# First expert's weights split by GpSimd and transfers; constants and first x on ScalarE's queue; the root with operands in PSUM

## The edit

1. The first expert goes the way of the others: high part by a converting transfer, negation on GpSimd, raw matrix added by a transfer. ScalarE and VectorE no longer split it. Its second matrix is requested only when the second pair's transposed x has landed (`s_xt[1]`). The code from expert 1 on differs only in its counts.
2. `sort_c` is issued by ScalarE's queue instead of SyncE's, and so is x of the first two pairs.
3. In the root, `eps`, `var`, `by_var`, `cubic`, `by_half` and the product `by_guess` lie in PSUM, in the bank of `ps_yt`. No operation of it reads two tensors from SBUF. `by_var` is computed twice, once into each memory, so there is one small operation more in a step.

```diff
-            pool.wait_ge(s_sort_c, 16)
-            pool.dma_start(wi_rows(wi_raw[:]), wi_of(slice(0, 1))).then_inc(s_raw_wi, 16)
-            load_gb(slice(0, 1), 0)
-            pool.dma_start(wo_rows(wo_raw[:]), wo_of(slice(0, 1))).then_inc(s_raw_wo, 16)
-            pool.wait_ge(s_first_lo, 1)
-            tell(0, s_wi_split)
-            pool.wait_ge(s_first_lo, 2)
-            pool.wait_ge(s_gb, 32)
-            tell(1, s_wo_split)
+            first = slice(0, 1)
+            pool.wait_ge(s_sort_c, 16)
+            pool.dma_start(wi_rows(place(wi_sb, 0, 0)), wi_of(first)).then_inc(s_wi_hi, 16)
+            pool.dma_start(wi_rows(wi_raw[:]), wi_of(first)).then_inc(s_raw_wi, 16)
+            pool.wait_ge(s_wi_hi, 16)
+            negate(wi_sb, 0, 1)
+            pool.wait_ge(s_raw_wi, 16)
+            pool.dma_start(place(wi_sb, 0, 1), wi_raw[:], accum_op=ALU.add).then_inc(s_wi_sum, 16)
+            pool.wait_ge(s_xt[1], 32)
+            pool.dma_start(wo_rows(place(wo_sb, 0, 0)), wo_of(first)).then_inc(s_wo_hi, 16)
+            pool.dma_start(wo_rows(wo_raw[:]), wo_of(first)).then_inc(s_raw_wo, 16)
+            load_gb(first, 0)
+            pool.wait_ge(s_wi_sum, 16)
+            tell(0, s_wi_split)
+            pool.wait_ge(s_wo_hi, 16)
+            negate(wo_sb, 0, 2)
+            pool.wait_ge(s_raw_wo, 16)
+            pool.dma_start(place(wo_sb, 0, 1), wo_raw[:], accum_op=ALU.add).then_inc(s_wo_sum, 16)
+            pool.wait_ge(s_wo_sum, 16)
+            pool.wait_ge(s_gb, 32)
+            tell(1, s_wo_split)
...
         @block.sync
-            sp.dma_start(sort_sb[:], sort_c).then_inc(s_sort_c, 16)
-            load(0, 0)
-            load(0, 1)
+            load(0, 0, x_elsewhere=True)
+            load(0, 1, x_elsewhere=True)
...
         @block.scalar
+            act.dma_start(sort_sb[:], sort_c).then_inc(s_sort_c, 16)
...
+            act.wait_ge(s_idx, 1)
+            for n in range(2):
+                load_x(act, neighbours(act, n * PER_PAIR + IN_SEQ, [NSEQ - 1] * 2), n)
...
-            first_high(wi_raw, place(wi_sb, 0, 0), s_raw_wi)
-            first_high(wo_raw, place(wo_sb, 0, 0), s_raw_wo)
...
         @block.vector
-            for n, (raw, tile) in enumerate(((wi_raw, wi_sb), (wo_raw, wo_sb))):
-                dve.wait_ge(s_first_hi, n + 1)
-                nc.vector.tensor_tensor(place(tile, 0, 1), raw[:], place(tile, 0, 0), ALU.subtract)\
-                    .then_inc(s_first_lo, 1)
...
+        root = ps_yt[:, D:D + 12].rearrange("p (n two) -> p n two", two=2)
+        eps, var, by_guess, by_var, cubic, by_half = [root[:, n, :] for n in range(6)]
...
-                linked(nc.vector.tensor_tensor(square[:, 0, :], guess[:, 0, :], guess[:, 0, :], ALU.mult))
+                linked(nc.vector.tensor_tensor(by_guess, guess[:, 0, :], var, ALU.mult))
                 wait_linked()
-                linked(nc.vector.tensor_tensor(by_var[:], square[:, 0, :], var[:], ALU.mult))
+                nc.vector.tensor_tensor(by_var, by_guess, guess[:, 0, :], ALU.mult)
+                linked(nc.vector.tensor_tensor(by_var_sb[:], by_guess, guess[:, 0, :], ALU.mult))
...
-                linked(nc.vector.scalar_tensor_tensor(cubic[:], by_var[:], -10.0 / 3.0 * ROOT_GUESS ** 2,
-                                                      by_var[:], ALU.add, ALU.mult))
+                linked(nc.vector.scalar_tensor_tensor(cubic, by_var, -10.0 / 3.0 * ROOT_GUESS ** 2,
+                                                      by_var_sb[:], ALU.add, ALU.mult))
...
-                linked(nc.vector.tensor_tensor(square[:, 1, :], guess[:, 1, :], guess[:, 1, :], ALU.mult))
+                linked(nc.vector.tensor_tensor(by_guess, guess[:, 1, :], var, ALU.mult))
                 wait_linked()
-                linked(nc.vector.scalar_tensor_tensor(by_half[:], square[:, 1, :], -0.5, var[:], ALU.mult, ALU.mult))
+                linked(nc.vector.scalar_tensor_tensor(by_half, by_guess, -0.5, guess[:, 1, :], ALU.mult, ALU.mult))
```

More of the change, by code:

```diff
@@ L198, in bass_adapter_moe @@
         mv = sb("mv", [P, 2, 2])
-        var = sb("var", [P, 2])
-        eps = sb("eps", [P, 2])
         zero = sb("zero", [1, 1])
@@ L207, in bass_adapter_moe @@
         guess = sb("guess", [P, 3, 2])
[L208 to L211, removed]
+        by_var_sb = sb("by_var_sb", [P, 2])
         ps_wi = psum("ps_wi", [P, NHALF, BANK])
@@ L273, in bass_adapter_moe @@
         s_gb = sem("s_gb")
-        s_first_hi = sem("s_first_hi")
-        s_first_lo = sem("s_first_lo")
         s_negated = sem("s_negated")
@@ L364, in store, with load_x @@
                           o_sb[SEQ * s:SEQ * s + SEQ, k, :]).then_inc(s_out[k], 16)
+        def load_x(eng, seqs, k):
+            for s in range(2):
+                eng.dma_start(x_sb[SEQ * s:SEQ * s + SEQ, k, :], x[ds(seqs[s], 1)].rearrange("o s d -> (o s) d"))\
+                    .then_inc(s_x[k], 16)
         def iterations(eng, step, first, last, turns):
@@ L383, in _, with load @@
             sp.dma_start(ids_i[:], ids).then_inc(s_ids, 16)
-            sp.dma_start(sort_sb[:], sort_c).then_inc(s_sort_c, 16)
             sp.dma_start(small_sb[:], small).then_inc(s_small, 16)
-            def load(u, k):
+            def load(u, k, x_elsewhere=False):
                 *seqs, dom0, dom1 = neighbours(sp, (u * RING + k) * PER_PAIR + IN_SEQ, [NSEQ - 1] * 2 + [NDT - 1] * 2)
@@ L396, in load @@
                         .then_inc(s_dw[k], 16)
-                for s in range(2):
-                    sp.dma_start(x_sb[SEQ * s:SEQ * s + SEQ, k, :], x[ds(seqs[s], 1)].rearrange("o s d -> (o s) d"))\
-                        .then_inc(s_x[k], 16)
+                if not x_elsewhere:
+                    load_x(sp, seqs, k)
             sp.wait_ge(s_idx, 1)
-            load(0, 0)
-            load(0, 1)
+            load(0, 0, x_elsewhere=True)
+            load(0, 1, x_elsewhere=True)
             load(0, 2)
@@ L440, in _, with negate @@
             nc.gpsimd.memset(zero[:], 0.0).then_inc(s_zeroed, 1)
-            pool.wait_ge(s_sort_c, 16)
-            pool.dma_start(wi_rows(wi_raw[:]), wi_of(slice(0, 1))).then_inc(s_raw_wi, 16)
-            load_gb(slice(0, 1), 0)
-            pool.dma_start(wo_rows(wo_raw[:]), wo_of(slice(0, 1))).then_inc(s_raw_wo, 16)
-            pool.wait_ge(s_first_lo, 1)
-            tell(0, s_wi_split)
-            pool.wait_ge(s_first_lo, 2)
+            def negate(tile, r, n):
+                nc.gpsimd.tensor_scalar(place(tile, r, 1), place(tile, r, 0).bitcast(F32), -1.0, 1.0,
+                                        ALU.mult, ALU.mult).then_inc(s_negated, 1)
+                pool.wait_ge(s_negated, n)
+            first = slice(0, 1)
+            pool.wait_ge(s_sort_c, 16)
+            pool.dma_start(wi_rows(place(wi_sb, 0, 0)), wi_of(first)).then_inc(s_wi_hi, 16)
[9 more added lines that the diff above has]
+            pool.wait_ge(s_wi_sum, 16)
+            tell(0, s_wi_split)
+            pool.wait_ge(s_wo_hi, 16)
[3 more added lines that the diff above has]
+            pool.wait_ge(s_wo_sum, 16)
             pool.wait_ge(s_gb, 32)
@@ L454, in _ @@
             pool.wait_ge(s_zeroed, 1)
[L456 to L460, removed]
             for r in range(1, NEXP):
@@ L472, in _ @@
                 load_gb(e, r)
-                pool.wait_ge(s_wi_hi, 16 * r)
-                negate(wi_sb, r, 2 * r - 1)
+                pool.wait_ge(s_wi_hi, 16 * (r + 1))
+                negate(wi_sb, r, 2 * r + 1)
                 pool.wait_ge(s_raw_wi, 16 * (r + 1))
                 pool.dma_start(place(wi_sb, r, 1), wi_raw[:], accum_op=ALU.add).then_inc(s_wi_sum, 16)
-                pool.wait_ge(s_wo_hi, 16 * r)
-                negate(wo_sb, r, 2 * r)
+                pool.wait_ge(s_wo_hi, 16 * (r + 1))
+                negate(wo_sb, r, 2 * r + 2)
                 pool.wait_ge(s_raw_wo, 16 * (r + 1))
                 pool.dma_start(place(wo_sb, r, 1), wo_raw[:], accum_op=ALU.add).then_inc(s_wo_sum, 16)
-                pool.wait_ge(s_wi_sum, 16 * r)
+                pool.wait_ge(s_wi_sum, 16 * (r + 1))
                 tell(2 * r, s_wi_split)
-                pool.wait_ge(s_wo_sum, 16 * r)
+                pool.wait_ge(s_wo_sum, 16 * (r + 1))
                 pool.wait_ge(s_gb, 32 * (r + 1))
@@ L488, in _ @@
         def _(act):
+            act.dma_start(sort_sb[:], sort_c).then_inc(s_sort_c, 16)
             for tile, row in ((ln_g_sb, ln_gamma), (ln_b_sb, ln_beta)):
                 act.dma_start(tile[:], row.rearrange("(o d) -> o d", o=1).partition_broadcast(P)).then_inc(s_ln, 16)
-            def first_high(raw, high, landed):
-                act.wait_ge(landed, 16)
-                nc.scalar.activation(high, raw[:], ACT.Copy).then_inc(s_first_hi, 1)
             act.wait_ge(s_zeroed, 1)
@@ L696, in _ @@
             nc.vector.memset(mv[:], 0.0).then_inc(s_o, 1)
-            nc.vector.memset(by_half[:], 0.0).then_inc(s_wo_read, 1)
+            nc.vector.memset(by_half, 0.0).then_inc(s_wo_read, 1)
```

(17 more changed lines are left out.)

## The program it belongs to

```python
def L0(x, domain):                                   # x: (64, 64, 256)
    hidden = gelu(x @ down_W.T + down_b)             # 64 wide
    hidden = hidden @ expert_W[domain].T + expert_b[domain] + domain_emb[domain]
    y = hidden @ up_W.T + up_b + x
    return (y - mean(y)) * rsqrt(var(y) + 1e-5) * ln_gamma + ln_beta

def L1(x, expert):
    h = gelu(x @ Wi[expert] + bi[expert])            # Wi: (8, 256, 1024)
    r = h @ Wo[expert] + bo[expert] + x              # Wo: (8, 1024, 256)
    return (r - mean(r)) * rsqrt(var(r) + 1e-12) * gamma[expert] + beta[expert]
```

## Where the time went without the edit

| what | value |
| --- | --- |
| time, median of 3 runs | 333.36 us (332.56 to 335.92) |
| the profiled execution's own time, and its span | 334.2 us, 332.5 us |
| busy TensorE / VectorE / ScalarE / GpSimd | 296.4 / 268.0 / 226.9 / 75.6 us |
| chain that ended last: TensorE / VectorE / issue / DMA | 74% / 11% / 6% / 5% of the span |
| ordinary step, from the start of one bias matmul L937 to the next | 7.77 us |
| first `inner` matmul of pair 0 (L884) | 30.88 us |
| spacing of `inner` matmuls at 31 to 34 us, and from 37.5 us on | 0.43 us, 0.23 us |
| `sort_c` issued, then landed 5.68 us later | 1.48 us |
| transfers of `xt_sb` from issue to landing, first 60 us | 5.5 us |
| negation of a matrix on GpSimd (L458) | 1.9 us |
| small VectorE operations of the root | 0.16 us each; ten of them took 1.04 to 1.84 us, each during a negation |
| TensorE idle before L914 for VectorE's `ht_lo` | 1.1 us in two waits |

### Profiler output for the unedited kernel

One profiled execution on the slowest core, in us unless ns is written; L12 is line 12 of the kernel. 1 busy time (PEld: TensorE's weight loads), 2 busy tenths in 40 slices (PEclk: granted clock), 3 DMA queues, 4 the chain that ended last, 5 costly groups with the idle time before them and its releaser, 6 DMA issues.

```text
span 332.5 us, 9459 instructions
## 1 busy us (share of the span) xinstructions
PE 296.4 (89%) x2008; PEld 269.4 (81%) x2009; DVE 268.0 (81%) x914; ACT 226.9 (68%) x692; POOL 75.6 (23%) x100
## 2 busy tenths in 40 slices
PE   0637999999999999999889998999799999999990
PEld 0425899989998899899879987999699999999980
DVE  2677778888889888988977898788968888888865
ACT  1162877777777777777677777777767777777760
POOL 1205331433325151505332351205400000000000
PEclk9999999999999999999999999999999999999997
DMA  4858996999699979998996999678972222200101
GB/s 140 226 164 284 332 245 132 309 352 220 133 374 320 219 212 361 277 211 285 355 231 169 364 308 217 200 216 238 260 168 71 74 56 55 55 19 21 26 18 32
DMA packets 44575, 66.09 MB, mean 199 GB/s; under 512 B 5713, under 2 KB 36177, under 8 KB 42769
## 3 DMA queue, kind: packets, MB, share of 16 engines
q0 software_dynamic: 16320, 48.24, 53.6%
q1 hardware_dynamic: 27872, 17.37, 21.9%
q10 hardware_dynamic: 368, 0.33, 0.4%
HBM read 46.51 MB, written 4.72 MB: 154 GB/s over the span
## 4 chain that ended last, share of the span: by engine, by line
PE 74%; DVE 11%; issue 6%; DMA 5%; ACT 1%; POOL 1%; ACTq 0%; DVEq 0%; SPq 0%
PE ps_wo L914 9%; PE ps_wo L909 9%; PE ps_wi L884 9%; PE ps_wo L910 9%; PE ps_wi L885 9%; PE ps_wi L889 9%; PE ps_ht L926 8%; PE ps_l L970 4%; DMA wo_raw<-in_wo 3%; PE ps_yt L961 3%; PE ps_l L990 2%; DMA sort_sb<-in_sort_c 2%; DVE guess L821 2%; PE ps_wo L937 1%; PE ps_wo L954 1%
## 5 line engine op out<-in xcount | busy, mean ns | idle before, releaser
L542 ACT ACTIVATE ps_ht<-ps_ht,small_sb 128x128 f32<-128x128 f32 x288 | 80.0, 345 | 2.0 <-PE ps_ht L926 1.2
L909 PE MATMUL ps_wo<-wo_sb,ht_hi 128*128 x288 | 73.2, 286 | 0.3
L910 PE MATMUL ps_wo<-wo_sb,ht_hi 128*128 x288 | 72.5, 283 | 0.0
L884 PE MATMUL ps_wi<-wi_sb,yt_hi 128*128 x144 | 63.2, 439 | 0.0
L527 ACT ACTIVATE yt_hi<-ps_yt 128x256 fp32r<-128x256 f32 x36 | 13.8, 383 | 65.7 <-PE ps_yt L961 65.7
L885 PE MATMUL ps_wi<-wi_sb,yt_hi 128*128 x144 | 57.3, 398 | 0.0
L909 PEld LDWEIGHTS ps_wo<-wo_sb,ht_hi 128*128 128x128 f32 x288 | 54.9, 191 | 2.7 <-issue 1.2
L910 PEld LDWEIGHTS ps_wo<-wo_sb,ht_hi 128*128 128x128 f32 x288 | 55.0, 191 | 0.0
L728 DVE TENSOR_TENSOR ht_lo<-ps_ht,ht_hi 128x512 fp32r<-128x512 f32 x72 | 49.8, 691 | 3.3 <-ACT ht_hi L549 1.6
L914 PE MATMUL ps_wo<-wo_sb,ht_lo 128*128 x288 | 46.9, 285 | 1.1 <-DVE ht_lo L728 1.1
L889 PE MATMUL ps_wi<-wi_sb,yt_lo 128*128 x144 | 45.1, 394 | 0.0
(11 more groups left out here) (139 smaller groups left out, 497.2 us busy)
## 6 DMA issues: line engine op xcount, KB each, us to landing
wi_raw<-in_wi POOLq DMA_DIRECT2D x8, 1024.0 KB, 5.7
wo_raw<-in_wo POOLq DMA_DIRECT2D x8, 1024.0 KB, 8.8
wi_sb<-in_wi POOLq DMA_DIRECT2D x7, 1024.0 KB, 10.5
wo_sb<-in_wo POOLq DMA_DIRECT2D x7, 1024.0 KB, 14.8
wi_sb<-wi_raw POOLq DMA_DIRECT2D x7, 1024.0 KB, 9.1
wo_sb<-wo_raw POOLq DMA_DIRECT2D x7, 1024.0 KB, 9.6
xt_sb<-in_x_t SPq DMA_DIRECT2D x72, 64.0 KB, 5.4
x_sb<-in_x SPq DMA_DIRECT2D x72, 64.0 KB, 5.8
```

Of the source, the lines that this page charges most:

```text
L542: last = nc.scalar.activation(ps_ht[:, n, cols], ps_ht[:, n, cols], ACT.Gelu, bias=bi_sb[:, ds(expert * NIC + (n * CPB + c), 1)])
L884: mm(o, yt_hi[:, rows], wi_sb[:, ds(at + (c * INNER + n * BANK), BANK)], start=(c == 0), stop=False)
L909: mm(o, ht_hi[:, c * P:c * P + P], wo_sb[:, ds(wo_at + c * D, D)], start=False, stop=False)
L910: mm(o, ht_hi[:, c * P:c * P + P], wo_sb[:, ds(wo_at + (WSZ + c * D), D)], start=False, stop=False)
```

## Expected

TensorE was taken to bound the steps, with late expert 2 weights making it wait before pair 7. The sum was 333.4 + 13.5 + 1 - 4 = 343.9 us; the forecast was 343.5 us, range 338 to 348.

## Measured

New time over old: 1.0384, so slower.

The changed kernel takes 347.76 us, median of 4 runs (344.9 to 350.85), against 333.71 us before. The ratio is 1.0384 with a 95% interval of 1.0292 to 1.0477. It is slower, as forecast, and 4.3 us above the forecast of 343.5. The profiled execution took 348.09 us and its span is 346.4 us.

The account below looks back on a forecast made before the run.

Parts of the forecast that it names:

- TensorE would stand before pair 7: At expert 2's first use: its first matrix is ready at about 98.6 us, so TensorE waits about 13.5 us.
- the chain of weight loads: GpSimd's loads: expert 1's transfers begin only after expert 0's second report, so the change moves the whole chain later.
- The end of the chain: Expert 2's first matrix report: about 41.5 + 31.3 + 25.8 = 98.6 us, against 82.01 before the change.
- TensorE's gain at the start: Start of kernel: ScalarE and VectorE freed of the split and `sort_c` sooner gain perhaps 2 us, swallowed by pair 7's wait.
- The wait for the first expert's second matrix: TensorE at the start: a wait of some 2 us, swallowed by the wait before pair 7.
- The restart: TensorE behind pair 7's wait: matmuls at half pace after the idle time may cost 1 us more.
- The root's return: Behind pair 7: the root no longer stalls while GpSimd negates, giving back about 4 us with side effects.
- The other side of the forecast: First expert's transfers finish by 27 us, expert 2 arrives in time, about 328 us; faster by over 1% had chance 0.05.

## Review

### Why the prediction was right in mechanism and direction, and 4.3 us short

The prediction was that the kernel would be slower because TensorE would stand before pair 7, the first pair of expert 2, for expert 2's weights. The sum was 333.4 + 13.5 (that wait) + 1 (restart at half pace) - 4 (given back by the root, the small VectorE operations that work out the inverse root) = 343.9 us. The forecast was 343.5, 0.4 below its own sum without a reason given, with a range of 338 to 348. The kernel took 347.76 us, which is 0.2 us inside the top of the range; one of its four runs, of 350.85 us, lies outside.

**The main cause is the chain of weight loads, and it is shown.** GpSimd reports each matrix when both of its parts are ready, and its queue requests an expert's weights only after both matrices of the expert ahead have been reported. The new split puts a negation and a transfer that adds into the first expert's turn and holds its second matrix back, so its second report moved from 23.74 us to 42.62. Expert 1 has only two pairs, 15.5 us of ordinary steps, against the 28.7 us that its own turn of loads takes, and expert 2's first matrix was ready at 97.55 us where TensorE had begun with it at 85.06. TensorE stood 9.5 us there and 6.9 us at the start, and the step behind pair 7 began 16.2 us late. With the old split put back and the rest of the change left in, the report came at 79.01 us, pair 7 did not wait, and the kernel took 323.48 us. With the new split alone it took 352.84 us against 333.12.

**The end of the chain was met within 1.1 us, in part because errors cancelled.** The first expert's second report was put at 41.5 us and came at 42.62. On the way its second matrix was requested at 18.14 us, not at about 21; its converting transfer took 12.3 us, not 9; GpSimd then stood 2.45 us for the raw matrix, a wait that the prediction did not have; and the adding transfer took 7.7 us, not 8.9. Expert 1's turn was put at 31.3 us, which was expert 2's in the kernel before (expert 1's own was 32.5), and took 28.7; the stretch from there to expert 2's first report was put at 25.8 and took 26.2. So that report came at 97.55 us where 98.6 was said, and meeting it so closely was partly luck. The mechanism was not: with the first expert's second report moved ahead by 5.9 us, by requesting its second matrix at once, expert 2's moved ahead by 4.6.

**TensorE's gain at the start was swallowed, as said.** The constants landed at about 3.9 us instead of 7.2 on ScalarE's queue, and the first `inner` matmul started at 26.90 us instead of 30.88. That head start of TensorE did not reach the end. What the earlier constants gave the chain of loads did: with the new split alone, and the constants on SyncE's queue, expert 2's first report came 1.8 us later, at 99.36. The wait for the first expert's second matrix was put at some 2 us and took 6.9; that error cost nothing in the sum, since pair 7's wait takes up what TensorE gains or loses before it. With waits of 6.9 us (the whole change), 2.6 (the new split alone) and none (the second matrix requested at once) the step behind pair 7 started 6.8, 6.5 and 6.4 us after expert 2's first report. In the last of these the time fell by 3.9 us, about as much as that report moved (4.6), and not by 6.9.

**The restart was under-sized.** Behind the wait TensorE was granted half its clock from 98 to 103 us:

```profile
98.00:103.00 5.00, 4.98 (x17) 4.42 (x18) 0.93 (x3) 2.92 (x11) 0.00 (x0) 0.50 0.86 194
103.00:112.00 9.00, 9.00 (x61) 8.22 (x61) 6.17 (x22) 6.19 (x20) 4.66 (x8) 0.99 0.66 240
```

(These are stretches of the changed kernel; the columns are the stretch and its length, then busy time and count of PE, PEld, DVE, ACT and POOL, PEclk, DMA share and GB/s.) Clock 0.50 is 1.2 of 2.4 GHz, and TensorE was idle for 9.5 us before. Its first matmul behind the wait started at 98.02 us instead of 84.27, so the wait itself came to 13.8 us, where 13.5 was said. Pair 7's first `inner` matmul was then 14.6 us late (99.62 instead of 85.06), and the step behind it 16.2. So the restart cost 2.4 us, 0.8 ahead of that matmul and 1.6 behind it, where the sum had 1. Wait and restart make 16.2 us, where the sum had 14.5.

**The root's return is the other term that was mis-sized in this kernel.** The sum had 4 us; from the step behind pair 7 to the end only 2.3 us came back (242.1 instead of 244.4). Against the kernel with the new split alone, from expert 2's first report on, it was 3.5 (248.9 and 252.3). With 16.2 and 2.3 in place of 14.5 and 4 the sum gives 347.3 us. The stalls themselves are gone: in the kernel before ten of the root's operations took 1.04 to 1.84 us instead of 0.16, one of them here, beside the negation that it meets (VectorE's and GpSimd's timelines):

```profile
231.18 1.65 DVE L821 SCALAR_TENSOR_TENSOR guess<-by_half,guess 128x2 f32<-128x2 f32 x1
...
230.92 1.91 POOL L458 TENSOR_SCALAR wi_sb<-wi_sb 128x2048 fp32r<-128x2048 f32 x1 [3.08 <-DMA wi_sb<-in_wi]
```

The small operation ends with the negation at 232.83 us. After the change none of the 39 takes more than 0.17 us; the same operation of the changed kernel, all of its executions:

```profile
L824 DVE SCALAR_TENSOR_TENSOR guess<-ps_yt,guess x39: 148/150/159, 24.8 to 342.4; 128x2 f32<-128x2 f32 x39
```

This is in line with the Trainium skill, "SBUF — State Buffer", section "Who interferes with whom": a VectorE instruction with two inputs in SBUF contends with a GpSimd instruction that reads SBUF, and one with at most one such input, outside the two-port modes, does not. All ten long operations had two tensors from SBUF, and the subtraction into `ht_lo`, which has one of its two in PSUM, took its usual 0.69 us when the same negation began during it.

**What ate part of the return** is another cost, which differs between the traced executions. At a loop turn TensorE idles up to 1.7 us with no releaser in the profile, and behind such a gap the clock can drop. In the changed kernel:

```profile
251.48 0.35 PE L940 MATMUL ps_wo<-bo_sb,hot_sb 128*128 128x256 f32 x1 [1.53 <-issue]
...
254.00:258.00 4.00, 4.00 (x27) 4.00 (x26) 1.09 (x4) 0.83 (x3) 0.09 (x1) 0.65 1.02 211
```

The granted clock was 0.65 on average from 254 to 258 us, and that step took 9.72 us, where the steps behind the other such gaps took 8.2, so about 1.5 us went there. The kernel before shows four such gaps (4.1 us) and no dip, the changed one four (4.5 us) and a dip. The root put alone into the kernel before took 326.05 us, 7.1 us less than that kernel, with two gaps in its trace; so in a kernel where nothing waits for weights the root is worth more than the 4 us that were read from TensorE's waits. With the old split put back into the changed kernel the stretch behind pair 7 took 233.9 us, 8.1 less than in the changed kernel, with the same root and no gap. How much of such a difference belongs to the kernel and how much to the execution stays open, with one trace of each.

**The other side of the forecast** was a first expert ready by 27 us, giving about 328 us. Its second matrix was ready at 42.62 us. A time of 323.48 us did come out with the old split, by the new root and the earlier constants, whose gain the late chain outweighs in the whole change.

### What to carry to other kernels

Loads that are requested one after the other are a chain of their own, and a delay at its head reaches the consumer wherever the chain has least slack, here two experts later, behind one with only two pairs. Before moving work from busy engines to the queue that feeds them, compare each expert's report with the first use of its data; a margin of 3.1 us says what delay is free, and whatever the consumer gains ahead of its wait is lost in it. Small operations with two operands in SBUF beside a long GpSimd operation are worth a look at their longest time, not their median.

### What the runs showed of the hardware that was not expected

- Transfer of the constants (138.8 KB): 5.7 us from issue to landing on SyncE's queue behind another transfer in the kernel before, 4.8 us on that queue in the kernels with the root alone and with the new split alone, and 2.8, 3.1 and 3.4 us as the first transfer of ScalarE's queue, in the whole change, with the second matrix requested at once and with the old split. Which of queue and order does it was not tried.
- Gaps of TensorE at loop turns, 0.4 to 1.7 us with no releaser shown, came while the weights were being transferred, four in the kernel before and none in the fastest execution with the old split. Gaps of 1.53, 1.62 and 1.67 us stand ahead of stretches at a clock of 0.59 to 0.65 and steps of 9.7 us, but one of 1.70 us (with the second matrix requested at once, at 180 us) had an 8.24 us step behind it and no dip. What makes the gaps, and what decides on the dip, stays open.
- One TensorE wait of 9.5 us was followed by 5 us at half clock; one of 6.9 us at the start had 0.67 as the mean clock of its own stretch of 36 to 43 us and 0.84 over 43 to 60.
